# Attention and gated feed-forward on eight cores: products with V spread over the attention steps, and the fourth engine's weight products in halves

## The diff under test

In `weights` of GpSimd each multiplication of 128 x 3072 becomes two of 128 x 1536, the second behind a wait for the first. The four projections of V of unit 1 move from behind the 14 maxima tiles to between tiles 8 to 11, in place of matmuls of ones; ScalarE's copy of them moves behind the first exponentials. The parts of the products with V are put to other steps: one or two a step in steps (0, 0) to (0, 3) and one in (1, 1) to (1, 3), and from duo 1 on a matmul of ones is left in step (1, 0) alone. The copy of the quad's product moves from the fourth step of an even duo to the first step of the odd one, its transpose to the third step. VectorE's `normalise` moves accordingly, and `decode(3)` moves behind `weights(2)`. The last quad's transpose moves up by one and a half gate parts.

```diff
-        Y_STEP, AV_STEP, MAX_STEP = 3, 3, 1
+        Y_STEP, MAX_STEP = 2, 1
...
-                nc.gpsimd.tensor_tensor(w_ring[:, n % RING, a], code_16[:, n % 2],
-                                        scale_in[:, n % 2, a].unsqueeze(1).broadcast_to([P, 2, COLS]),
-                                        ALU.mult).then_inc((w_pool_hi, w_pool)[a], 1)
+                for e in range(2):
+                    if e == 1:
+                        wait_apart(pool, pool_spare, w_pool_part, 2 * n + a + 1)
+                    nc.gpsimd.tensor_tensor(w_ring[:, n % RING, a, e], code_16[:, n % 2, e], scale_in[:, n % 2, a],
+                                            ALU.mult).then_inc(((w_pool_part, w_pool_part), (w_pool_hi, w_pool))[e][a], 1)
...
-            v_part(1)
             for d in range(DUOS):
                 for k in range(TT):
-                    if k == AV_STEP and d % 2 == 0 and d > 0:
+                    if k == 0 and d % 2 == 1 and d > 1:
                         copy_av(d // 2 - 1)
+                    if (d, k) == (0, 2):
+                        v_part(1)
...
-                    for n in step_tiles(d, k):
+                    tiles = step_tiles(d, k)
+                    for n in tiles[0:1]:
+                        reduce_tile(n)
+                    if k == Y_STEP + 1 and d % 2 == 1 and d > 1:
+                        normalise(d // 2 - 1)
+                    for n in tiles[1:2]:
                         reduce_tile(n)
                     if k == MAX_STEP and d + 1 < DUOS:
                         max_low(d + 1)
-                    if k == Y_STEP and d % 2 == 1 and d > 1:
-                        normalise(d // 2 - 1)
...
-            decode(3)
             normalise(QUADS - 1)
...
             weights(2)
+            decode(3)
...
-            between = {(0, 0): (-1, 2, 0), (0, 1): (-1, 2, 1), (0, 2): (-1, 3, 0), (1, 2): (0, 0, 1), (1, 3): (0, 1, 0)}
-            behind = {(0, 2): (-1, 3, 1), (1, 1): (0, 0, 0), (1, 3): (0, 1, 1)}
+            between = {(0, 0): (-1, 1, 1), (0, 1): (-1, 2, 0), (0, 2): (-1, 3, 0), (0, 3): (-1, 3, 1),
+                       (1, 2): (0, 0, 1), (1, 3): (0, 1, 0)}
+            behind = {(0, 1): (-1, 2, 1), (1, 1): (0, 0, 0)}
...
-                        nc.tensor.matmul(psum[0:1, 6, :], one, one.broadcast_to([P, T]), start=True, stop=True)
-                if m == (TILES + AHEAD) // 2 - 1:
-                    for t in range(TT):
-                        project_v(1, t)
+                        project_v(1, at)
+                    elif n == 3 * TT:
+                        nc.tensor.matmul(psum[0:1, 0, :], one, one.broadcast_to([P, T]), start=True, stop=True)
...
-                    if d == 0 or (d % 2, k) not in between:
+                    if d == 0 or (d % 2, k) == (1, 0):
                         nc.tensor.matmul(psum[0:1, 2 * (k % 2), :], one, one.broadcast_to([P, T]), start=True, stop=True)
...
             gate_or_up(0, 1, first_rows, (0,))
+            transpose_y(g)
             gate_or_up(0, 1, first_rows, (1,))
-            gate_or_up(1, 0, first_rows, (0,))
-            transpose_y(g)
-            gate_or_up(1, 0, first_rows, (1,))
+            gate_or_up(1, 0, first_rows)
             gate_or_up(1, 1, first_rows)
```

More of the change, by code:

```diff
@@ L196, in build @@
         w_pool_hi = sem("w_pool_hi")
+        w_pool_part = sem("w_pool_part")
         gate_mm = sem("gate_mm")
```

## The program it belongs to

```python
def proj(W):                       # 16 heads of 16
    y = jnp.einsum('oc,bct->bto', W, x)
    return y.reshape(B, T, H, Dh).transpose(0, 2, 1, 3)
Q, K, V = (proj(Wq), proj(Wk), proj(Wv))
att = jnp.einsum('bhqd,bhkd->bhqk', Q, K) * (1.0 / math.sqrt(Dh)) + b[0]
att = att * m + (1.0 - m) * NEG_INF
y = jnp.einsum('bhqk,bhkd->bhqd', softmax(att), V)        # back to [B, C, T]
...
# Wg, Wu: 4096 x 512, Wd: 512 x 4096, 4-bit codes times a scale per block of 32
gate = jnp.einsum('th,nh->tn', xt, Wg)
up = jnp.einsum('th,nh->tn', xt, Wu)
gelu = jnp.tanh(0.7978845608028654 * (gate + 0.044715 * gate ** 3)) * gate * 0.5 + gate * 0.5
out = x + jnp.einsum('tn,hn->th', gelu * up, Wd)
```

## Where the time went without the edit

| | before |
|---|---|
| median of 3 runs | 209.47 us (209.06 to 209.67) |
| profiled execution | 208.77 us, span 206.9 us on the slowest core |
| spans of the cores | 204.9 to 206.9 us |
| TensorE busy | 197.6 us (95% of the span) |
| VectorE busy | 162.2 us (78%) |
| ScalarE busy | 111.5 us (54%) |
| GpSimd busy | 45.6 us (22%) |
| GpSimd's four weight products | 24.1 us, 6036 ns each |
| VectorE's 64 reductions of maxima | 41.1 us, 683 ns each |

### Its profile

The page is one execution under the profiler, slowest core; times in us unless marked ns, Lnnn a source line. Parts: engine busy times, 40 slices in busy tenths (PEclk is TensorE's granted clock), DMA queues, the critical chain, the costliest instruction groups (busy, mean ns, idle before and its releaser), DMA issues.

```text
span 206.9 us, 4090 instructions; the slowest of 8 cores (204.9 to 206.9 us)
## 1 busy us (share of the span) xinstructions
PE 197.6 (95%) x1701; PEld 130.6 (63%) x1701; DVE 162.2 (78%) x213; ACT 111.5 (54%) x111; POOL 45.6 (22%) x31
## 2 busy tenths in 40 slices
PE   8999798979999999999999999999999999999994
PEld 2444242212323358987878878878878878878872
DVE  6699979876898799869889978878878878845222
ACT  3777668775696971585743752742742743611120
POOL 6430089138299962000000000000000000000000
PEclk9999999996999999999999999999999999999999
DMA  6737040330221387160854672483573572400002
GB/s 137 203 92 226 16 143 2 156 78 1 79 77 32 86 200 184 41 189 1 191 144 93 149 189 79 117 188 59 136 177 70 140 152 46 109 0 3 0 0 101
DMA packets 10566, 21.14 MB, mean 102 GB/s; under 512 B 1603, under 2 KB 5507, under 8 KB 10548
## 3 DMA queue, kind: packets, MB, share of 16 engines
q1 hardware_dynamic: 9792, 19.73, 38.4%
q0 software_dynamic: 432, 0.99, 1.4%
q10 hardware_dynamic: 324, 0.17, 0.3%
HBM read 17.96 MB, written 1.32 MB: 93 GB/s over the span
## 4 chain that ended last, share of the span: by engine, by line
PE 84%; DVE 11%; DMA 2%; ACT 1%; issue 1%; ACTq 0%
PE psum L882 14%; PE psum L883 13%; PE psum L884 13%; PE psum L791 7%; DVE maxima L605 7%; PE psum L897 7%; PE psum L898 7%; PE psum L896 7%; PE psum L745 6%; PE psum L819 3%; DMA q_stack<-max_rows 2%; PE psum L769 1%; PE psum L710 1%; PE psum L813 1%; DVE code L577 1%
## 5 line engine op out<-in xcount | busy, mean ns | idle before, releaser
L882 PE MATMUL psum<-y_hi,w_ring 128*128 128x256 f16 (+1 forms) x288 | 72.1, 261 | 0.3 <-issue 0.3
L884 PE MATMUL psum<-y_hi,w_ring 128*128 128x256 f16 (+1 forms) x288 | 72.0, 261 | 0.0
L883 PE MATMUL psum<-y_lo,w_ring 128*128 128x256 f16 (+1 forms) x288 | 72.0, 261 | 0.0
L594 DVE TENSOR_TENSOR w_ring<-code,scale_in 128x3072 f16<-128x3072 f16 x28 | 47.9, 1751 | 0.0
L605 DVE TENSOR_REDUCE maxima<-psum 128x1 f32<-128x512 f32 x64 | 41.1, 683 | 6.6 <-PE psum L745 6.4
L448 ACT CAST code<-code 128x3072 f16<-128x3072 fp8e4 x15 | 41.2, 2747 | 0.0
L470 ACT ACTIVATE p_exp<-psum,any_scale 128x1024 f32<-128x1024 f32 x32 | 35.2, 1118 | 10.3 <-PE psum L769 9.5
L531 ACT CAST in_hi<-inter 128x512 f16<-128x512 f32 x16 | 9.9, 618 | 43.0 <-DVE inter L675 43.0
L882 PEld LDWEIGHTS psum<-y_hi,w_ring 128*128 128x128 f16 x288 | 28.2, 98 | 3.8 <-issue 1.3
L883 PEld LDWEIGHTS psum<-y_lo,w_ring 128*128 128x128 f16 x288 | 28.2, 98 | 2.6
L884 PEld LDWEIGHTS psum<-y_hi,w_ring 128*128 128x128 f16 x288 | 28.2, 98 | 2.5
(11 more groups left out here) (83 smaller groups left out, 179.7 us busy)
## 6 DMA issues: line engine op xcount, KB each, us to landing
scale_in<-scale_halves SPq DMA_DIRECT2D x32, 384.0 KB, 4.7
nibbles<-packed SPq DMA_DIRECT2D x16, 192.0 KB, 5.1
w_ring<-scales SPq DMA_DIRECT2D x1, 768.0 KB, 5.1
scale_halves<-w_ring POOLq DMA_DIRECT2D x1, 768.0 KB, 3.8
x_in<-x SPq DMA_DIRECT2D x2, 256.0 KB, 4.4
w_proj<-w_qkv SPq DMA_DIRECT2D x1, 384.0 KB, 6.3
k_stack<-qk_parts SPq DMA_DIRECT2D x3, 128.0 KB, 2.1
q_stack<-qk_parts SPq DMA_DIRECT2D x3, 128.0 KB, 2.1
```

The costliest lines, as they stand in the source:

```text
L594: nc.vector.tensor_tensor(w_ring[:, n % RING, a], code_16[:, n % 2], scale_in[:, n % 2, a].unsqueeze(1).broadcast_to([P, 2, COLS]), ALU.mu ...
L882: nc.tensor.matmul(dst, w_hi, y_hi[:, k, rows], start=(k == 0), stop=False)
L883: nc.tensor.matmul(dst, w_hi, y_lo[:, k, rows], start=False, stop=False)
L884: last = nc.tensor.matmul(dst, w_lo, y_hi[:, k, rows], start=False, stop=(k == TT - 1))
```

## On the chip

New time over old: 1.0061, so slower.

The changed kernel takes 210.84 us (median of four executions) against 209.47 us: ratio 1.0061, 95% interval 1.0033 to 1.009. A second measurement gave 1.0050 (1.0033 to 1.0068). It is slower, by about half a per cent.

A forecast was written before the change was run, and what follows sets the result against it. Up to about 72 us a rhythm shared by TensorE and VectorE was taken as the bound, TensorE being full behind it; 0.7 + 1.8 = 2.5 us off 209.5 gave 207.0 us, range 205.0 to 209.2.

The forecast's parts named there:

- The DMA wait and the slow stretch behind it: Wait of 1.3 us for maxima, then 7 us at a clock of 0.76 with 1.7 us lost; both taken as unchanged.
- The way to the other side: Slower case: second slow stretch 1.7 us, maxima wait 1.5 us more, decode(3) 1 us; ends at 211.2 us; slower 0.11.
- the 2.5 us of gains: Sum of 0.7 us from V's projections for unit 1 and 1.8 us from evened attention steps.
- One product with V to nearly every step: Attention from 28 us: evened steps and two fewer matmuls of ones a quad take away 1.5 to 2 us, counted 1.8.
- the 5.7 us of waits: VectorE's waits for maxima tiles from 28 us: 1.6 us behind the maxima's DMA, eleven others uneven steps and slow stretch.
- the first term of the sum: V's projections for unit 1, alone for 1.51 us with VectorE idle 1.05 us, moved between tiles: 0.7 us gained.
- The projections of V between the tiles: For unit 1, in place of matmuls of ones, costing perhaps 0.3 us there; 0.7 us gained.
- What the attention gains: Up to about 72 us; TensorE is full behind it, so the gain comes out of the time nearly whole.
- the halves of GpSimd's multiplication: GpSimd's 6.13 us multiplication held VectorE 6.26 us; halves let it in after about 3 us; nothing counted.
- VectorE's `decode(3)`, moved behind `weights(2)`: Behind the attention: with the halves, keeps the last normalisation off the path; nothing counted.

## Looking back

### Why the prediction was wrong

207.0 us was forecast, and 210.84 us was measured against 209.47 us. A duo is two of the 16 heads; the kernel works through eight duos, 0 to 7, and VectorE reduces tiles of scores to row maxima for each ahead of its turn.

**The main cause.** On nearly a third of its cores the changed kernel runs TensorE at half clock (0.50) for 6.8 us in all, where the kernel before has at most one stretch of 3.4 us on nearly every core. Executions of the changed kernel had 31% of cores with two such stretches, those of the kernel before 1%, and each stretch costs about 1.4 us of span (205.25, 206.6, 207.95 us with none, one, two). The metric takes the slowest of eight cores: its median went from 207.15 to 208.2 us. The low clock that the change adds follows a wait of 1.0 to 1.8 us for the row maxima of duo 3, whose DMA runs against a 384 KB load of scales; on the slowest core TensorE was busy 0.79 of 2.30 us, and then granted 0.50 for 6.8 us (on another core of that execution the two stretches were one near 27 us, which is no part of this, and one behind the wait); duos 2 and 3 took 16.2 us there and 12.2 us on a core without the wait. With that load held back the changed kernel took 207.6 us against 208.91 us (0.9936), with no core low there; the kernel before got nothing from the same edit (1.0018). With one matmul of ones back (a matmul whose result nothing reads), in the second step of odd duos, the changed kernel was level with the kernel before (1.0007): of six profiled cores that waited 1.2 us or more two went low, and without that matmul all 13 that waited 1.0 us or more did. With the attention steps of before it was near level too (1.0018). So the loss takes the wait and the missing matmul together.

The Trainium skill (TensorE: Matmul & The Clock Gate, "HAM oscillation — how this bites in real kernels") tells of a kernel whose waits for a DMA bring TensorE to half clock, so that the next matmuls start slow. The traces agree in kind: matmuls of 0.39 us took 0.60 us behind the wait. Its waits are of 3 to 5 us; here one of 1.3 us preceded a low clock on some cores, and one of 2.0 us did not on another, so the measurement stands and the length of the wait alone does not decide.

**The DMA wait and the slow stretch behind it were taken as unchanged.** This is the step that failed. The wait did stay as long as it was (1.3 us), but what followed it did not: of the five cores that waited in the kernel before one went low, for 3.4 us, and of the three in the changed kernel all, two for 6.8 us. The matmuls of ones that the change drops had been counted as work saved; the one put back cost no time that could be measured, and with it the clock mostly held. The way to the other side named both, fewer matmuls of ones and a second slow stretch, and priced the stretch at 1.7 us; it ended at 211.2 us. It was given too small a chance. That its 211.2 us is so near the 210.84 us is partly luck: the wait did not grow by the 1.5 us that it added, the decode did not cost the 1 us, and of the 2.5 us of gains set against them 1.0 us came on the fastest core.

**One product with V to nearly every step was to take away 1.5 to 2 us of VectorE's waits.** Nothing came. Duos 4 and 5 took 12.4 us before and 12.5 us after, on all cores. A tile with a part of a product takes 0.9 us of TensorE, a tile without takes VectorE's 0.6 us, and their numbers are the same in any order. The fault lay in the 5.7 us of waits. On the core that was read, 1.05 us of them is the wait behind the V projections, which the first term of the sum had already counted; 1.6 us is the wait behind the maxima's DMA; 1.55 us (0.41, 0.68 and 0.46) stands in and right behind the slow stretch. Only 1.5 us in seven pieces of 0.2 to 0.3 us is left, less than the 1.8 us counted. With two banks for maxima these look like the 0.3 us by which an interval with a product is longer than a reduction (argued, not tested).

**The projections of V between the tiles were to give 0.7 us.** Too small, but right in kind: on the fastest core the first exponential came 1.3 us earlier (27.2 against 28.5 us), of which 0.2 us went again in the first two duos; on the cores with a full clock up to there it came at 27.0 to 28.5 us against 28.5 to 29.0 us. In the end it didn't show in the time.

**What the attention gains was to come out of the time nearly whole.** It didn't. Duo 6 to the first down product took 0.9 us longer on the fastest core (22.4 against 21.5 us). 0.6 us of it is duo 6 itself, 5.6 against 5.0 us, with five parts of products instead of four (a part is 0.57 us, and the last duos have few maxima tiles to put it beside); with the steps of before it took 5.0 us again. Most of the rest is a wait of the last normalisation for GpSimd, which comes out when the attention ends early: 0.2 us over the other cores here, and up to 0.8 us with the steps of before. The fastest core gained 1.0 us in all (203.9 against 204.9 us).

**Nothing was counted for the halves of GpSimd's multiplication.** Right, as far as the time shows. With them whole again the changed kernel had 1.0051 against 1.0050 and 1.0061 with the halves. They do let VectorE in: its cast beside them took 4.56 us and not 7.46 us, and 1.76 us on cores where GpSimd was done with its multiplications. The Trainium skill (VectorE: DVE Perf Modes, "Two Vector instructions with no wait between them") names a second read interface of SBUF that VectorE's two-port modes share with GpSimd. The traces agree as far as they go: the same cast takes longer beside GpSimd, and less so beside the halves; which mode it runs in, no row shows.

**VectorE's `decode(3)`, moved behind `weights(2)`,** was expected, with the halves, to keep the last normalisation off the path. It brought that normalisation 1.7 us nearer and put its own 1.8 us behind it (8.0 instead of 9.7 us, 8.6 instead of 6.8 us); the sum moved by 0.1 us.

What stays open: in the kernel before the same matmul of ones could be taken out without loss (206.70 against 206.60 us for the slowest of four undisturbed cores). In its profiled execution three of the five cores that waited went low near 48 us all the same. A likely reason, argued only, is that the cores of the kernel before with a low clock at 25 us come to duo 3 too late to meet the load of scales, so that one core seldom has both: its two such cores waited 0.3 us or less, where one of the three in the changed kernel waited 1.35 us and went low twice. With V's projections earlier the order is another. No run took the V projections alone. Why the first matmuls behind the wait hold the clock on one core and not on another also stays open.

### What to carry to other kernels

A matmul that nothing reads can be free where TensorE waits for another engine anyway (putting one back cost nothing here), and it may be what holds the clock; before dropping one, look at the nearest wait for a DMA and at the granted clock of every core, not of the slowest alone. Before levelling steps, split the waits by cause and count the intervals bound by each engine: here 1.5 of 5.7 us was unevenness, and with the same number of each kind of interval two duos took the same time in another order (12.4 and 12.5 us). With a metric of the slowest of eight cores, a gain of 1 us on the quiet cores is undone by a stretch at half clock on one.

### What the runs showed of the hardware

The same program had low stretches on different cores from one execution to the next, each of 3.4 us or twice that. Waits of 1.0 to 1.8 us of TensorE for a DMA were followed by half clock on all 13 profiled cores that had them, and with one more matmul behind the wait on two of six (1.2 to 2.0 us). The DMA of the row maxima (two transfers of 8 x 128 f16) took 3.86 us beside the load of 384 KB, and a held load (issued once the maxima had landed) removed the wait on all eight cores. A VectorE cast took 1.76 us alone, 7.46 us beside GpSimd's multiplication and 4.56 us when that was cut in two.
